# Expert output rows of the last fourteen pairs turned by VectorE behind a DRAM hop, in place of TensorE

**Trace summary.** The page is one execution under the profiler, slowest core; times in us unless marked ns, Lnnn a source line. Parts: engine busy times, 40 slices in busy tenths (PEclk is TensorE's granted clock), DMA queues, the critical chain, the costliest instruction groups (busy, mean ns, idle before and its releaser), DMA issues.

```text
span 773.8 us, 18503 instructions
## 1 busy us (share of the span) xinstructions
PE 762.8 (99%) x6182; PEld 742.6 (96%) x6182; DVE 621.2 (80%) x1439; ACT 500.4 (65%) x1196; POOL 228.7 (30%) x233
## 2 busy tenths in 40 slices
PE   8999999999999999999999999999999999999997
PEld 8999999999999999989999999998999999999996
DVE  5788777777777777868899999988888887787773
ACT  6455655555555555677778777765766766666674
POOL 2112664333333333300000000016334344444411
PEclk9999999999999999999999999999999999999999
DMA  9956665463333333256766675423435435555543
GB/s 327 330 145 171 177 192 146 123 190 84 82 82 82 81 82 82 62 166 195 211 169 183 191 203 167 120 69 100 92 84 99 107 82 107 113 112 119 122 82 69
DMA packets 119061, 104.46 MB, mean 135 GB/s; under 512 B 72674, under 2 KB 97769, under 8 KB 118882
## 3 DMA queue, kind: packets, MB, share of 16 engines
q1 hardware_dynamic: 107970, 78.32, 35.3%
q0 software_dynamic: 10608, 24.77, 15.5%
q10 hardware_dynamic: 432, 0.79, 0.3%
HBM read 54.30 MB, written 49.68 MB: 134 GB/s over the span
## 4 chain that ended last, share of the span: by engine, by line
PE 92%; DVE 4%; DMA 2%; ACT 1%; issue 1%; SPq 0%; ACTq 0%; DVEq 0%; POOLq 0%
PE bank L461 36%; PE bank L482 31%; PE bank L620 12%; PE bank L606 11%; PE bank L652 2%; DMA wsrc<-smats 1%; DMA ein<-rows 1%; DMA yrow<-yrows,slot_i 0%; DMA rows<-ein,slot_i 0%; DMA yrows<-yo 0%; DVE xs L1485 0%; DVE wr_g L1171 0%; DVE rr L1473 0%; DVE pos L1159 0%; DVE bank L1195 0%
## 5 line engine op out<-in xcount | busy, mean ns | idle before, releaser
L461 PE MATMUL bank<-h,wm 128*128 128x128 f32 x2032 | 248.7, 275 | 0.4 <-ACT h L1045 0.3
L461 PEld LDWEIGHTS bank<-h,wm 128*128 128x128 f32 x2032 | 237.4, 192 | 1.4 <-ACT h L1045 0.8
L482 PE MATMUL bank<-xsp,wr_g 128*128 128x256 f32 x1152 | 166.4, 289 | 0.3 <-DVE wr_g L1171 0.2
L482 PEld LDWEIGHTS bank<-xsp,wr_g 128*128 128x128 f32 x1152 | 144.1, 188 | 0.8 <-DVE wr_g L1171 0.4
L1644 POOL DMA_INDIRECT yrow<-yrows,slot_i x64 | 73.2, 1143 | 212.1 <-DMA yrows<-yo 191.5
L1598 POOL TENSOR_TENSOR xs<-xs,h 128x256 f32<-128x256 f32 x63 | 45.6, 724 | 185.6 <-DVE h L1344 177.6
L620 PEld LDWEIGHTS bank<-wvr,hidr 128*128 128x128 f32 x768 | 94.3, 192 | 1.2
L620 PE MATMUL bank<-wvr,hidr 128*128 128x256 f32 x768 | 94.6, 283 | 0.0
L606 PE MATMUL bank<-einr,wkr 128*128 128x512 f32 x384 | 90.1, 390 | 0.0
L606 PEld LDWEIGHTS bank<-einr,wkr 128*128 128x128 f32 x384 | 71.1, 188 | 14.1
L1607 POOL DMA_INDIRECT rows<-ein,slot_i x64 | 75.6, 1182 | 14.6 <-issue 11.4
(11 more groups left out here) (162 smaller groups left out, 1244.9 us busy)
## 6 DMA issues: line engine op xcount, KB each, us to landing
rows<-zeros SPq DMA_DIRECT2D x4, 2048.0 KB
wkv<-w_key SPq DMA_DIRECT2D x16, 512.0 KB, 4.3
wkv<-w_value SPq DMA_DIRECT2D x16, 512.0 KB, 5.0
out<-xs SPq DMA_DIRECT2D x31, 256.0 KB, 3.2
out<-h POOLq DMA_DIRECT2D x31, 256.0 KB, 4.2
turned<-quad SPq DMA_DIRECT2D x244, 32.0 KB, 1.8
ein<-turned SPq DMA_DIRECT2D x61, 128.0 KB, 2.1
ein<-rows SPq DMA_DIRECT2D x60, 128.0 KB, 2.9
```

The source lines that it names most:

```text
L461: mm = pe.matmul(dst(o), w[:, k, o * P:(o + 1) * P], rhs(k), start=start and o == 0 and k == 0, stop=k == K - 1, skip_group_check=True)
L482: mm = pe.matmul(pair_of(bk)[:, o, :, :], wr_of(m)[:, m % 3, a, k, o * P:(o + 1) * P], rhs(b, k), start=not seeds and (o, k, a, b) == (0, ...
```

**Starting point.**

| what | value |
|---|---|
| time, median of three runs (lowest to highest) | 775.61 us (775.22 to 776.02) |
| the profiled execution's own time | 775.56 us |
| its span in the profile | 773.8 us |
| TensorE busy | 762.8 us (99%) |
| VectorE, ScalarE, GpSimd busy | 621.2, 500.4, 228.7 us |
| from 700 to 720 us: TensorE, VectorE, ScalarE busy | 20.00, 15.28, 14.01 us |
| from 700 to 720 us: granted TensorE clock, DMA share | 1.00, 0.55 |
| the transposes of line 652 on TensorE | x128, from 521.3 to 743.4 us |
| VectorE transpose of 128x256, line 1219, in the first stage | 436 ns (435 to 441) |
| hardware DMA queue from 200 to 300 us (a hop in 256-byte pieces and row loads) | 15120 packets, 24.6% of 16 engines (26 ns each) |

**Reference program.**

```python
x = x + L0(cond, x)      # GRU over 64 time steps, batch 128, width 256
x = x + L1(x, ids, cond) # mixture of 16 experts, see below
x = x + L2(cond, x)      # gated recurrence
x = x + L3(x, cond)      # tanh recurrence
# L1: every token goes to a slot of its expert, the experts work on slots, tokens fetch their slot's row
expert_out = einsum(square(relu(einsum(expert_in, w_key))), w_value)
y = out_pad[slot].reshape(B, T, D)
r = sigmoid(xr @ w_recept.T)
return r * y
# L2: gate = sigmoid(h @ Wh.T + z_t @ Wz.T + b);  h = tanh(h * (1 - alpha) + gate * z_t)
# L3: h = tanh(h @ Wh + x_t @ Wx + b)
```

**Change tried.**

`turn_y` of pairs 18 to 31 leaves TensorE's list (in pairs 15 to 28 of the stage). For these pairs the gathered rows are sent to `ytok` in DRAM, loaded back into `yblk` with their 32x32 blocks exchanged, and turned by one VectorE transpose (which turns 32x32 blocks in place) at the end of VectorE's list of a pair. Their gathers come one pair earlier, and SyncE's list of stores is unrolled, with loads and sends ahead of each store.

```diff
+YV = 18
...
+            yblk = sb("yblk", [P, 2, 2 * D])
...
+        def by_vector(n, ahead):
+            return n >= YV if isinstance(n, int) else not ahead
+        def hops(n):
+            return n // 2 - YV // 2 if isinstance(n, int) else n
...
-            store_x3(0, 0, 0)
-            store_x3(1, 1, 0)
-            with sp.Fori(1, NP // 2 - 1) as i:
-                store_x3(2 * i, 0, i)
-                store_x3(2 * i + 1, 1, i)
-            store_x3(NP - 2, 0, NP // 2 - 1)
+            def send_y(n):
+                q = n % 2
+                for s in range(2):
+                    sp.wait_ge(gath[2 * q + s], 16 * (n // 2 + 1))
+                wait_past(sp, y_in[q], 64 * hops(n))
+                sp.dma_start(ytok[q, :, :], yrow[:, 2 * q:2 * q + 2, :].rearrange("b s d -> b (s d)"))\
+                  .then_inc(y_sent[q], 16)
+            def load_y(n):
+                q = n % 2
+                sp.wait_ge(y_sent[q], 16 * (hops(n) + 1))
+                if n >= YV + 2:
+                    sp.wait_ge(yT_mm, 2 * n - 2)
+                for i in range(4):
+                    sp.dma_start(yblk[i * Q:(i + 1) * Q, q, :].rearrange("c (f j a) -> c f j a", f=2 * K, a=Q),
+                                 ytok[q, :, :].rearrange("(j c) (f i a) -> i c f j a", c=Q, i=4, a=Q)[i])\
+                      .then_inc(y_in[q], 16)
+            for n in range(NP - 1):
+                if YV <= n + 4 < NP:
+                    load_y(n + 4)
+                if YV <= n + 5 < NP:
+                    send_y(n + 5)
+                store_x3(n, n % 2, n // 2)
...
# TensorE's pair_c
-                if exists(n + 3):
+                if exists(n + 3) and not by_vector(n + 3, ahead):
...
-                if exists(n + 3) and not full:
+                if exists(n + 3) and not full and not by_vector(n + 3, ahead):
...
# VectorE
+            def turn_y(n, q, done):
+                dve.wait_ge(y_in[q], 64 * (done + 1))
+                dve.wait_ge(yT_mm, 2 * n)
+                dve.wait_ge(ry_ready, n - 1)
+                dve.transpose(Y[q][:, :], yblk[:, q, :]).then_inc(yT_mm, 2)
...
# at the end of VectorE's pair_c
+                if exists(n + 3) and by_vector(n + 3, ahead):
+                    turn_y(n + 3, 1 - q, i + 1 + q - YV // 2)
...
# GpSimd's gather
-                wait_past(pool, yT_mm, t - 3)
+                if n - 2 < YV:
+                    wait_past(pool, yT_mm, t - 3)
+                else:
+                    pool.wait_ge(y_sent[q], 16 * (hops(n - 2) + 1))
...
# GpSimd's pair_c
-                if exists(n + 4):
-                    for s in range(2):
-                        gather(n + 4, q, s, i + 2)
+                for m in (n + 4, n + 5):
+                    if 0 <= m < NP and (m < YV) == (m == n + 4):
+                        for s in range(2):
+                            gather(m, m % 2, s, m // 2)
...
+    ytok = nc.dram_tensor("ytok", (2, P, 2 * D), F32, kind="Internal").ap()
```

More of the change, by code:

```diff
@@ L80, in exists, with build @@
     return end > 2 if not isinstance(m, int) else start <= m < end
-def build(nc, x, cond, ids, cmats, mats, smats, vecs, w_key, w_value, out, turned, rows, yrows):
+def build(nc, x, cond, ids, cmats, mats, smats, vecs, w_key, w_value, out, turned, rows, yrows, ytok):
     with ExitStack() as ctx:
@@ L225, in build @@
         gath = [sem(f"gath{i}") for i in range(4)]
+        y_sent, y_in = [sem("y_sent0"), sem("y_sent1")], [sem("y_in0"), sem("y_in1")]
         dx2_ready, xr_ready, xr_hi, xr_lo = sem("dx2_ready"), sem("xr_ready"), sem("xr_hi"), sem("xr_lo")
@@ L1713 @@
     yrows = nc.dram_tensor("yrows", (NSLOT + 1, D), F32, kind="Internal").ap()
-    build(nc, *args, out, turned, rows, yrows)
+    ytok = nc.dram_tensor("ytok", (2, P, 2 * D), F32, kind="Internal").ap()
+    build(nc, *args, out, turned, rows, yrows, ytok)
     r = run_bass_kernel_spmd(nc, [laid], core_ids=[0])
```

**After the run.** Change in run time: -0.49%.

The changed kernel takes 771.57 us (median of 5 runs, 771.31 to 772.30) against 775.61 us (775.11 to 776.02): the ratio is 0.9951, with a 95% interval of 0.9937 to 0.9966. It is faster by 4.0 us; the profiled span falls from 773.8 to 769.8 us.

What follows compares the result with a forecast made beforehand. The prediction took TensorE to bound the stage in which the change acts. From 775.6 us it took 6.2 us of transposes off and added 1.4 us lost behind the tanh: 770.8 us, range 769.0 to 775.0.

Steps and rivals of the forecast that it cites:

- The main cause: In the stage that TensorE bounds, 28 groups of transposes at 0.22 us leave its path: 6.2 us off.
- The loss behind the tanh: In the half with the x2 projection, the products would wait for the third recurrence's tanh: 0.1 us a pair, 1.4 us.
- The transpose's fit: At a pair's end on VectorE, the added transpose, estimated at 0.87 us, fits in 1.41 us idle if data landed.
- The risk of the hop: On the DMA engines, share passes 1, backlog expected absorbed; if saturated, period 7.2 us, about 781 us; slower 0.15.

**Why the prediction was right, and where a size was off.**

**The main cause** was forecast: TensorE bounded the stage, and 28 groups of transposes at 0.22 us, 6.2 us, left its list. This is the main cause of the gain of 4.0 us. It is shown by putting these transposes back into the changed kernel, unused, with everything else of the change kept: 775.85 us against 775.45 us of the kernel before on the same chip, the whole gain gone. The prediction was 770.8 us, the measurement 771.57 us, inside the range.

**The loss behind the tanh** of the third recurrence, which the recurrent products in one of a pair's two halves follow, was forecast at 0.1 us a pair, 1.4 us in all. With the loop described next out of the way, pairs took 6.48 to 6.49 us, against 6.84 - 0.44 = 6.40: about 0.09 us a pair, 1.2 us over 14 pairs. The size was right, but it was assumed and not worked out: the tanh's end, 705.58 us, was compared with the products' first matmul at 705.87. What follows the tanh is their weight load, in the kernel before at 705.76:

```profile
705.76 1.86 PEld L461 LDWEIGHTS bank<-h,wm 128*128 128x128 f32 x16
```

Without the 0.22 us of transposes it would come at 705.54, 0.04 us ahead of the tanh's end. In the changed kernel it comes 0.05 us behind that end, and the same with VectorE's list written out and ScalarE's copy cut. So the estimate from these rows is 0.04 + 0.05 = 0.09 us. The kernel before also had the long piece already, in its last pairs, which have no transposes (1.79 us in the pairs that have them):

```profile
746.87 1.87 PE bank L461 x16
...
753.31 1.88 PE bank L461 x16
```

That the tanh sets this limit is read from the traces; no run shortened it.

**The term that was left out** is a second loss. The sum had the transposes and the tanh alone, as if VectorE and ScalarE had slack otherwise; at a pair of 6.84 us they had. At 6.5 us a loop without TensorE in it ends last: VectorE's list up to the sum at the pair's end, ScalarE's rounding copy that waits for that sum, and the gate sigmoid that stands behind the copy in ScalarE's order, with the tanh behind it. It makes pairs of 6.55 to 6.60 us instead of 6.49. With VectorE's list written out instead of looped the kernel took 770.39 us; with the copy cut to an eighth of its size 770.27 us; with both 770.38 us; the changed kernel 771.57 us. The loop is thus worth about 1.2 us, and shortening either part of it is enough: each kernel's interval by itself still touches the changed kernel's, but the three agree within 0.12 us and their pairs take 6.48 to 6.49 us. The account: 775.6 - 6.2 + 1.2 (tanh) + 1.2 (loop) = 771.8 us, 0.2 above the measurement; the last term is itself a difference of two measured times.

In the changed kernel the chain of waits itself runs through this loop once, from 665.73 to 670.46 us: a gate sigmoid, VectorE's list up to the sum, the copy, the next gate sigmoid, the tanh, and then the products, whose weight load waited 0.29 us for the tanh. It is the only wait of these products (line 492) that the profile names between 640 and 745 us (us in total, times, longest):

```profile
PEld bank L492 <- ACT h L1082: 0.3, 1, 0.3
```

The kernel before already showed the loop's pieces. From the gate product at 704.95 us to the sum at the pair's end, 709.97, VectorE was idle for 0.15 us only, before line 1485. ScalarE's copy (line 1034) ended at 703.72 + 0.63 = 704.35 us, 0.08 us before the gate sigmoid (line 1039) began:

```profile
703.72 0.63 ACT L1034 ACTIVATE x3s<-xs 128x512 fp32r x1 [0.78 <-DVE xs L1501]
704.43 0.63 ACT L1039 ACTIVATE g<-bank,vec 128x128 f32<-128x128 f32 x2
...
707.38 0.69 DVE L1485 TENSOR_TENSOR xs<-xs,rr_on  x1 [0.15 <-DVE rr_on L1473]
```

The prediction looked at VectorE's one long idle stretch, where the transpose had to fit, and not at the stretch that had next to none.

**The transpose's fit** held: 0.72 us (estimated at 0.87), inside idle time that shrank from 1.41 us to 0.59 us. The Trainium skill, page "VectorE: DVE Perf Modes", section "The three transpose paths", says that VectorE turns 32x32 blocks only. The change is built on that: the load exchanges the blocks and VectorE turns each one; no run here shows whether another way would do.

**The risk of the hop** was over-sized. The prediction had the DMA engines' share pass 1; it rose from 0.55 to 0.95. The 2048 pieces of 128 bytes a pair were counted at 26 ns each. In the changed kernel, from 660 to 740 us, the hardware queue took 46.4% of 16 x 80 us = 594 us. If the 12 stores and 11 sendings in it took 11.0 us each, as a store did before, they are 253 us of that, and the other 341 us go to 12 loads (48 issues of 64 KB). By this estimate a load costs about 28 us of engine time a pair and not 53, or 14 ns a piece. At that load VectorE's transpose waited for its data in none of its 14 executions, and without hop and transpose altogether the kernel took 771.32 us, the same within the measurement. The Trainium skill, page "DMA: Bandwidth & Descriptors", section "Specifications", has transfers under 512 bytes below line rate. The trace agrees, by the same estimate: 128 bytes in 14 ns are about 9 GB/s on an engine, the stores' 256 KB in 11.0 us of engine time 23.8 GB/s.

**What stays open.** At 663.75 us VectorE starts one instruction 0.23 us late in the changed kernel, and the two pairs behind it take 6.73 and 6.67 us. The profiles of all five kernels that have VectorE's transpose show one such late start, of 0.21 to 0.23 us, between 662 and 671 us; those of the kernel before and of the one without hop and transpose show none. It may be the 0.25 us between the medians of 771.57 and 771.32 us, which is within the measurement; its cause was not looked for.

**What to carry to other kernels.**

Work taken off an engine that ends last in a stage comes back in full only down to the next loop. So before counting on it, add up each loop that doesn't pass through that engine, with the order of each engine's list in it, and compare it with the shortened period. A copy that is needed late can stand ahead of an operation that is needed at once, and an in-order engine then makes it a part of the critical loop. Measuring a side path (here the hop) by itself, with the old bound put back, tells whether it is free as long as that bound holds.

**What the runs showed of the hardware.**

- VectorE's instructions inside a hardware loop started later than the same ones written out: the sum behind the product that it waits for came 0.84 us behind it in the loop and 0.72 us written out, and the written-out list made pairs of 6.49 us instead of 6.55 to 6.60. In the loop the trace has a register instruction of 69 ns for this sum in VectorE's queue, in each of 11 executions, and written out it has none; that this is the whole 0.12 us is not shown.
- TensorE can be reported busy for 20.00 of 20.00 us and still wait: in the changed kernel 16 matmuls took 1.98 us instead of 1.78, and of the table by stretch only the weight loads (19.68 of 20.00 us) and the count of matmuls (173; 175 with VectorE's loop written out) told it.
- At a DMA share of 0.95 and 198 GB/s the loads of 128-byte pieces landed early enough for all 14 transposes, and a 256 KB store's median landing time rose only from 3.2 to 3.7 us.
